# An attention block: the first batch's PV operands built in place and stored later, and VectorE's order in the first G changed

## What was changed

ScalarE writes the rounded PV operands straight into pv_hi and VectorE writes the remainders into pv_lo. ScalarE waits for the WM copies to have been stored and for all of G ahead of the first such write. After the seven remainders, two large stores copy pv_hi and pv_lo to HBM behind the loads of the next batch's input; V of the first batch waits for the remainders, not for a load. VectorE computes the sum S3 right after S4, ahead of h_lo P3; in the setup, one of two weight remainders goes behind S1, and one WM remainder is moved ahead of h_lo P6.

```diff
-            for t in range(POOL_TILES, CT):
-                weight_lo(dve, ws_lod, 1, t)
+            weight_lo(dve, ws_lod, 1, CT - 1, (0,))
             h_s1(dve, 0)
+            weight_lo(dve, ws_lod, 1, CT - 1, (1,))
             wm_lower(dve, range(3, 4))
             h_lo_half(dve, 0, P5)
             h_s2(dve, 0)
-            wm_lower(dve, range(4, 5))
+            wm_lower(dve, range(4, 6))
             h_lo_half(dve, 0, P6)
             h_lo_half(dve, 0, P2)
-            wm_lower(dve, range(5, 7))
+            wm_lower(dve, range(6, 7))
             scores_offset(dve)
...
                 if (r, i, p) == (0, 0, P1):
-                    pe.wait_ge(pv_in, at(b, 32, 32))
+                    if first:
+                        pe.wait_ge(pv_lod, 7)
+                    else:
+                        pe.wait_ge(pv_in, at(b, 32, 0))
...
             def pv_hi_half(p):
-                nc.scalar.activation(pk_hi[p].bitcast(F32R), pk_lo[p], ACT.Copy).then_inc(pv_hid, 1)
+                nc.scalar.activation(pv_hi[:, p, :, :], pk[p], ACT.Copy).then_inc(pv_hid, 1)
...
             if before is None:
                 act.wait_ge(pv_raw, 2)
+                act.wait_ge(wm_kept, 32)
+                act.wait_ge(g_mm, GN)
                 pv_hi_half(P1)
...
-                    nc.vector.tensor_tensor(pk_lo[p].bitcast(F32R), pk_lo[p], pk_hi[p],
+                    nc.vector.tensor_tensor(pv_lo[:, p, :, :], pk[p], pv_hi[:, p, :, :].bitcast(F32),
                                             ALU.subtract).then_inc(pv_lod, 1)
...
             if before is None:
                 h_lo_half(dve, b, P4)
                 h_s4(dve, b)
+                h_s3(dve, b)
                 h_lo_half(dve, b, P3)
-                h_s3(dve, b)
                 h_lo_half(dve, b, P7)
...
-                for k, p in enumerate(PV_ORDER):
-                    sp.wait_ge(pv_lod, k + 1)
-                    sp.dma_start(quarter(pv_keep[1][:, p * C:(p + 1) * C]), pk_lo[p]).then_inc(pv_kept, 16)
-                sp.wait_ge(pv_kept, PV_KEPT)
-                sp.wait_ge(pv_kept_hi, PV_KEPT)
+                sp.wait_ge(pv_lod, 7)
...
                 if before is None:
-                    load_values_operands()
+                    for k, w in enumerate((pv_hi, pv_lo)):
+                        sp.dma_start(pv_keep[k], w[:, :, :, :].rearrange("p k t c -> p (k t c)").bitcast(F32)).then_inc(pv_kept, 16)
...
                 sp.wait_ge(v_mm, at(b, VN, VN))
+                if before is None:
+                    sp.wait_ge(pv_kept, 32)
```

More of the change, by code:

```diff
@@ L201, in group_norm_attention @@
         v_mm, v_hid, v_lod = sem("v_mm"), sem("v_hid"), sem("v_lod")
-        pv_kept_hi = sem("pv_kept_hi")
         v_seed, v_out7, v_add = sem("v_seed"), sem("v_out7"), sem("v_add")
@@ L450, in group_norm_attention @@
         PB21, PB22 = pk_raw[1][:, :, 0:HC], pk_raw[1][:, :, HC:C]
-        pk_lo = {P1: PB11, P2: PB21, P3: PB22, P6: PB12, P5: quarter(xs_b[:, 1, 0:CH]),
+        pk = {P1: PB11, P2: PB21, P3: PB22, P6: PB12, P5: quarter(xs_b[:, 1, 0:CH]),
                  P7: quarter(xs_b[:, 1, CH:N]), P4: quarter(tot[:, 1, :])}
-        pk_hi = {P1: ob[:, 0:2, 0:HC], P6: ob[:, 0:2, HC:C], P2: res[:, 0:2, 0:HC], P3: res[:, 0:2, HC:C],
-                 P5: quarter(xs_b[:, 0, 0:CH]), P7: quarter(xs_b[:, 0, CH:N]), P4: quarter(tot[:, 0, :])}
-        PV_KEPT = len(PV_ORDER) * 16
         PV_FROM = [ps[:, 4:6, :], ps[:, 6:8, :]]
@@ L517, in weight_hi, with weight_lo @@
                 nc.scalar.activation(WS_HI[pair][:, i, t, :], RAW[pair][:, i, t, :], ACT.Copy).then_inc(ws_hid, 1)
-        def weight_lo(eng, lod, pair, t):
-            for i in range(2):
+        def weight_lo(eng, lod, pair, t, which=(0, 1)):
+            for i in which:
                 eng.wait_ge(ws_hid, (pair * CT + t) * 2 + i + 1)
@@ L877, in v_p7 @@
                     if before is None:
-                        act.wait_ge(pv_kept, PV_KEPT)
-                        act.wait_ge(pv_kept_hi, PV_KEPT)
+                        act.wait_ge(pv_lod, 7)
                     else:
@@ L957, in act_batch @@
             if before is None:
-                act.wait_ge(h_sum, 4)
                 pv_hi_half(P2)
@@ L1098, in values_operands @@
                 dve.wait_ge(h_lod, HN)
-                nc.vector.tensor_tensor(pk_lo[P5], PB12, PB11, ALU.subtract).then_inc(pv_sum, 1)
-                nc.vector.tensor_tensor(pk_lo[P7], PB22, PB12, ALU.subtract).then_inc(pv_sum, 1)
+                nc.vector.tensor_tensor(pk[P5], PB12, PB11, ALU.subtract).then_inc(pv_sum, 1)
+                nc.vector.tensor_tensor(pk[P7], PB22, PB12, ALU.subtract).then_inc(pv_sum, 1)
                 dve.wait_ge(pv_sum, 2)
-                nc.vector.tensor_tensor(pk_lo[P6], PB22, pk_lo[P5], ALU.subtract).then_inc(pv_sum, 1)
+                nc.vector.tensor_tensor(pk[P6], PB22, pk[P5], ALU.subtract).then_inc(pv_sum, 1)
                 dve.wait_ge(pv_sum, 3)
-                dve.wait_ge(changed, 1)
-                nc.vector.tensor_tensor(pk_lo[P4], PB21, pk_lo[P6], ALU.subtract).then_inc(pv_sum, 1)
+                nc.vector.tensor_tensor(pk[P4], PB21, pk[P6], ALU.subtract).then_inc(pv_sum, 1)
                 dve.wait_ge(pv_sum, 4)
@@ L1346, in max_over_partitions @@
                     pool.wait_ge(changed, 1)
-                    pool.wait_ge(pv_kept, PV_KEPT)
-                    pool.wait_ge(pv_kept_hi, PV_KEPT)
+                    pool.wait_ge(pv_lod, 7)
                 pool.wait_ge(maxed, at(b, 14, 11 if ch == 0 else 14))
@@ L1356, in sum_over_partitions @@
                 nc.gpsimd.partition_all_reduce(tot[:, ch, :], acc[:, ch, :], P, RADD).then_inc(sum_all, 1)
-            if before is None:
-                for k, p in enumerate(PV_ORDER):
-                    pool.wait_ge(pv_hid, k + 1)
-                    pool.dma_start(quarter(pv_keep[0][:, p * C:(p + 1) * C]), pk_hi[p]).then_inc(pv_kept_hi, 16)
             max_over_partitions(0)
```

## What the kernel has to compute

```python
h = group_norm(x, w, b)                          # 16 batches, 512 channels, 32x32 positions, 32 groups
qkv = einsum('bchw,oc->bohw', h, qkv_w) + qkv_b  # q, k, v
attn = softmax(einsum('bnc,bmc->bnm', q, k) * C**-0.5, axis=-1)
h = einsum('bnm,bmc->bnc', attn, v)
h = einsum('bchw,oc->bohw', h, proj_w) + proj_b
return x + h
```

## Where the time went without the edit

| | |
|---|---|
| median of 3 runs | 1981.36 us (1981.34 to 1982.12) |
| profiled execution | 1981.68 us, span 1979.9 us |
| PE busy | 1964.4 us (99%) |
| DVE busy | 1646.9 us (83%) |
| ACT busy | 1003.0 us (51%) |
| POOL busy | 287.0 us (14%) |
| PE idle before the first S products' group | 1.5 us, of it 0.7 on DVE g_lo L1067 |
| PE idle before the V products' group | 1.2 us, on DMA pv_lo<-pv_keep |

### Its profile

The page is one execution under the profiler, slowest core; times in us unless marked ns, Lnnn a source line. Parts: engine busy times, 40 slices in busy tenths (PEclk is TensorE's granted clock), DMA queues, the critical chain, the costliest instruction groups (busy, mean ns, idle before and its releaser), DMA issues.

```text
span 1979.9 us, 29034 instructions
## 1 busy us (share of the span) xinstructions
PE 1964.4 (99%) x9904; PEld 1676.0 (85%) x9904; DVE 1646.9 (83%) x2368; ACT 1003.0 (51%) x1525; POOL 287.0 (14%) x315
## 2 busy tenths in 40 slices
PE   8999999999999999999999999999999999999999
PEld 6788888888888888888888888888888888888887
DVE  7787887978879798796987979788797887979868
ACT  7464454644545455454654546445454454545542
POOL 2130110201102021120201103011020110202001
PEclk9999999999999999999999999999999999999999
DMA  5524415244152522425233252341524315252232
GB/s 197 197 95 130 152 61 201 80 151 151 32 201 82 191 108 68 165 85 201 95 106 139 95 181 98 139 153 44 201 80 156 146 36 198 85 201 96 81 111 75
DMA packets 74779, 250.60 MB, mean 127 GB/s; under 512 B 13760, under 2 KB 14784, under 8 KB 66560
## 3 DMA queue, kind: packets, MB, share of 16 engines
q1 hardware_dynamic: 74064, 248.41, 35.3%
q0 software_dynamic: 688, 1.85, 0.3%
HBM read 209.20 MB, written 40.96 MB: 126 GB/s over the span
## 4 chain that ended last, share of the span: by engine, by line
PE 94%; DVE 3%; DMA 2%; ACT 1%; issue 0%; SPq 0%; DVEq 0%; ACTq 0%
PE ps L433 31%; PE ps L434 31%; PE ps L435 31%; DMA pv_lo<-pv_keep 1%; DMA xs_b<-in_x 1%; DVE h_lo L380 0%; DVE st L1146 0%; DVE acc L1157 0%; DVE g_lo L1067 0%; DVE v_lo L1183 0%; ACT h_hi L376 0%; DMA pv_keep<-tot 0%; DVE pt_lo L1164 0%; SPq L469 0%; DVE wm_lo L584 0%
## 5 line engine op out<-in xcount | busy, mean ns | idle before, releaser
L433 PE MATMUL ps<-pt_hi,v_hi 128*128 128x512 f32 x1024 | 398.7, 389 | 0.3 <-DVE pt_lo L1164 0.3
L434 PE MATMUL ps<-pt_lo,v_hi 128*128 128x512 f32 x1024 | 398.5, 389 | 0.0
L435 PE MATMUL ps<-pt_hi,v_lo 128*128 128x512 f32 x1024 | 398.4, 389 | 0.0
L433 PE MATMUL ps<-g_hi,h_hi 128*128 128x512 f32 x896 | 348.9, 389 | 1.5 <-DVE g_lo L1067 0.7
L434 PE MATMUL ps<-g_lo,h_hi 128*128 128x512 f32 x896 | 348.6, 389 | 0.0
L435 PE MATMUL ps<-g_hi,h_lo 128*128 128x512 f32 x896 | 348.6, 389 | 0.0
L433 PE MATMUL ps<-pv_hi,h_hi 128*128 128x256 f32 x896 | 253.6, 283 | 1.2 <-DMA pv_lo<-pv_keep 1.2
L435 PE MATMUL ps<-pv_hi,h_lo 128*128 128x256 f32 x896 | 253.6, 283 | 0.0
L434 PE MATMUL ps<-pv_lo,h_hi 128*128 128x256 f32 x896 | 253.6, 283 | 0.0
L1351 POOL PARTITION_ALL_REDUCE tot<-acc x32 | 70.8, 2213 | 1109.0 <-DVE acc L1140 1109.0
L433 PEld LDWEIGHTS ps<-pt_hi,v_hi 128*128 128x128 f32 x1024 | 192.3, 188 | 40.2 <-DVE pt_lo L1164 0.7
(11 more groups left out here) (157 smaller groups left out, 3404.6 us busy)
## 6 DMA issues: line engine op xcount, KB each, us to landing
res<-in_x SPq DMA_DIRECT2D x31, 1024.0 KB, 5.2
pv_hi<-pv_keep SPq DMA_DIRECT2D x16, 1792.0 KB, 7.3
pv_lo<-pv_keep SPq DMA_DIRECT2D x16, 1792.0 KB, 11.2
wm_hi<-wm_keep SPq DMA_DIRECT2D x15, 1792.0 KB, 7.6
wm_lo<-wm_keep SPq DMA_DIRECT2D x15, 1792.0 KB, 11.3
xs_b<-in_x SPq DMA_DIRECT2D x17, 1024.0 KB, 5.0
xs_a<-in_x SPq DMA_DIRECT2D x16, 1024.0 KB, 4.9
ob<-in_x SPq DMA_DIRECT2D x15, 1024.0 KB, 7.0
```

What stands on the lines that cost most here:

```text
L433: nc.tensor.matmul(ps[:, bank, cs], lh, rh, start=first, stop=False, skip_group_check=seeded)
L434: nc.tensor.matmul(ps[:, bank, cs], lh, rl, start=False, stop=False, skip_group_check=seeded)
L435: return nc.tensor.matmul(ps[:, bank, cs], ll, rh, start=False, stop=last, skip_group_check=seeded)
```

## Timing with the edit

New time over old: 0.998, so close to no change.

The kernel after takes 1977.55 us (median of 16 runs, 1977.2 to 1978.42); the kernel before, run beside it, 1981.64 us (16 runs). The ratio is 0.998, 95% interval 0.9973 to 0.9986: 4.1 us or 0.2% faster. The profiled execution took 1977.62 us, span 1975.8 us, 4.1 us under the span before.

The account below looks back on a forecast made before the run. TensorE was taken as the bound, 1964.4 of 1979.9 us busy, with gains only in the first batch. 2.6 us (VectorE's order) plus 1.3 (reload) made 3.9, less a little for a new short wait: 1977.7 us, range 1976.8 to 1979.3.

Parts of the forecast that it names:

- VectorE's order is worth 2.6 us: VectorE's row in the first G: moved weight and wm_lo remainders and S3 fill idle times; G ends about 2.6 us sooner.
- 3.55 idle: VectorE's idles before four h_lo subtractions in the first G, 0.59, 0.58, 1.19 and 1.19 us, waiting for ScalarE's rounding.
- TensorE's waits for h_lo and for the bank sum go: First G: TensorE's waits for h_lo (1.2 us) and the bank sum of line 1038 (0.9 us) should go.
- the deduction for a new short wait: The sum of 3.9 us was lowered by "a little" for a new short wait; no place or size given.
- S itself keeps its length: S of the first batch: its start moves by about 2.6 us with g_lo, and its own short waits stay.
- The reload costs 1.3 us: Between S and PV, first batch: 1.34 us lost to pv_lo landing; operands made in place are there some 20 us before.
- Stores collide with nothing: The stores after the PV operands have until PV ends and collide with nothing on the path.
- The way to slower: ScalarE held up by its new waits: ScalarE, waiting for wm stores and all of G before pv_hi, delays S's seeds several us; about 1984 us; slower 0.03.
- The chances: Whole kernel: faster by over 0.2% 0.42, within 0.2% 0.55, slower 0.03.

## Afterwards

### Why the prediction was nearly right, and where it was off

The forecast was 1977.7 us, 1976.8 to 1979.3; the kernel took 1977.55. **The main cause of the 4.1 us is two gains in the first batch that act separately: S starts 2.64 us sooner because VectorE's row in the first G has its idle times filled, so that TensorE waits less in G, and V starts a further 1.34 us sooner because its operands no longer come by DMA. The remaining 0.11 us is the restart that V's first matmuls no longer need.** 2.64 + 1.34 + 0.11 = 4.09, the gain at the first output matmul (119.20 to 115.11 us).

That the time itself came within 0.15 us is partly luck. The forecast was counted from 1981.36 us, a gain of 3.66. Measured side by side the gain was 4.09, so the forecast of it was 0.43 us low, and the kernel before stood 0.28 us higher in those runs; the two nearly cancel.

- *VectorE's order is worth 2.6 us.* Right. With the new order alone, PV still reloaded, the kernel took 1979.12 us beside 1981.74. Counted from the first h_lo, S started 2.75 us sooner there; of that, computing the sum S3 ahead of h_lo P3 gave 1.55 us and the two remainders moved in the setup 1.20, each by itself. The forecast credited 2.6 us out of 3.55 idle, on the ground that ScalarE would be late by about 0.9 us for the last operand; it was late by 0.78, and 3.55 less 0.78 is 2.77. Only 2.64 of it shows in the span, because the profiled execution of the kernel after came to its first h_lo 0.12 us later.
- *TensorE's waits for h_lo and for the bank sum go.* One step failed here. Two of the three waits for h_lo and the one for the bank sum went; beyond the ordinary pitch they had been 0.71, 0.70 and 1.03 us from start to start. The third wait for h_lo, ahead of product P6, stayed when counted from start to start: 0.55 us before (37.91 to 38.46), 0.54 after (37.42 to 37.96), although the list of waits no longer names it. The forecast allowed for a small new one, and it came: the second half of the split weight remainder now arrives behind TensorE's demand, and two matmuls stand 0.37 us apart (32.11 to 32.48) in place of 0.23. Neither cost anything at the end: the chain of the kernel after that leads to the start of S runs from 26 to 55 us through VectorE and ScalarE alone, and TensorE still idles 0.65 us for g_lo (0.75 before). G's last matmul starts 2.53 us sooner (56.73 to 54.20) and the gap from there to S is 0.11 shorter. So the deduction for a new short wait, which took the forecast from a gain of 3.9 to 3.66, should not have been made. The sum of 3.9 before it was 0.19 us low: 0.04 on the order (2.64 for 2.6), 0.04 on the reload (1.34 for 1.3), and 0.11 for the restart, which the forecast did not count.
- *S itself keeps its length.* Right: 39.50 us from first to last matmul in both, and in the kernel with the operands in place alone.
- *The reload costs 1.3 us.* Right, 1.34. With the operands in place alone the kernel took 1980.4 us beside 1981.74, and V followed S at the ordinary pitch of 0.23 us. The last lower half is ready at 73.8 us (73.11 plus 0.68), 21 us before V.
- *Does the reload move with VectorE?* The sum needed this silently: had the reload landed at a fixed time, the order would have paid only together with the operands in place. With the order alone the wait at V stayed at 1.15 us (1.19 before), so the reload follows the last remainder. The chain of the kernel before, in its own numbers: last remainder at 76.4 us, last small store requested at 77.36, landed 4.1 us later, pv_lo requested at 82.90 behind three other loads, landed at 98.9.
- *Stores collide with nothing.* Right. The last lands at about 91.3 us, and the WM load that overwrites its source is requested at 115.31. That the 3.67 MB fewer read bytes (209.20 to 205.53 MB) bring nothing else is seen from the rest: 4.09 us were won by the first output matmul, 4.1 us over the whole span.
- *The way to slower: ScalarE held up by its new waits.* It did not happen. The second WM store was requested at 40.05 us and landed 10.6 us later, G's last matmul started at 54.20, and ScalarE comes to its first pv_hi at 61.35 us, without an idle before it.
- *The chances* gave 0.55 to a change within 0.2% and 0.42 to a larger gain. The ratio of the medians is 0.9979, just on the other side; the interval of the ratio (0.9973 to 0.9986) holds both.

### What to carry to other kernels

When two engines alternate on a chain (one rounds, the other subtracts), each idle time of the one is a place for an independent instruction of about that length, and a producer moved ahead of the idle lets the other engine start early as well. Here two such moves filled different idle times and their gains added up: 1.55 and 1.20 us apart, 2.75 together. A wait on a DMA at a stage's end is priced from start to start at the consumer, not from the transfer's length: here a store and reload of 3.67 MB cost 1.34 us, because S hid the rest. Where a place in SBUF comes free before its new content is due, make the content there and let the copy out run behind.

### What the runs showed of the hardware

- A stop of TensorE costs more than its idle. The first 128x512 matmul of S, after a wait, takes 0.50 us in the records instead of 0.39, and the next one starts 0.34 us behind it instead of 0.23; V's first two lay 0.22 us apart after the wait and 0.12 without it. So these stops add about 0.1 us each, and the V stage took 20.26 us to the first output matmul with the stop, 20.15 without. The granted clock was 1.00 in every 20 us stretch of this in both kernels. "TensorE: Matmul & The Clock Gate" of the Trainium skill, in "Step-by-step: what each phase is for", has the drain of one matmul overlap the fill of the next in a stream, while an isolated one cannot hide its drain. By that a stop loses an overlap, and the starts agree in direction: the stream lost 0.1 us beyond its wait. How the loss is shared between drain, fill and issue no run here shows.
- A store and a load of 1792 KB at the same place in the queue, behind two 1024 KB loads and another 1792 KB, both landed 16.0 us after their request (load before, store after; the store took 15.7 in the kernel with only the operands in place). The one ahead of each landed after 10.8 us as a load and 12.3 us as a store.
- The last small store of the kernel before, 256 KB on SyncE's queue behind six others of its kind, landed 4.1 us after its request; the first of the seven took 2.2. "DMA: Bandwidth & Descriptors" of the Trainium skill, in "Anatomy of one DMA — SWDGE (gpsimd) path", puts a DMA issued by GpSimd at a fixed 2.0 us, most of it the target's write receipt, plus its bytes at 436 GB/s, which for 256 KB is 2.6 us as an estimate. GpSimd's own stores of 256 KB in the kernel before come near it at first: the three requested before SyncE's began took 2.6 to 3.1 us. The four requested beside SyncE's took 2.9 to 5.0 us. For a store among others it is the measurement that counts.
